# A decoder layer on one core: the order of the first weight loads against x, eight warm-up products in place of eleven, and two steps of the M product in front of the rows' turn

## The chip, the cores and the metric

The kernel runs on one core of a Trainium2 chip. The metric is the device time of one execution in microseconds. The engines are TensorE (PE; its weight loads are shown apart as PEld), VectorE (DVE), ScalarE (ACT), GpSimd (POOL) and SyncE (SP), which here only issues the DMAs, all into one queue and in the order of the program.

## The reference

The inputs are x (8, 100, 512), a context (8, 722, 512), a mask and nine weight matrices. A layer has three stages, each added to x:

```python
x = x + scan(layernorm(x))       # g, v, d = h Wg^T + bg, h Wv^T + bv, h Wd^T + bd
                                 # h_t = a_t h_{t-1} + sigmoid(g) tanh(v), a = 0.001 + 0.998 sigmoid(d)
x = x + cross_attention(layernorm(x), ctx)   # q = h Wq^T, k = ctx Wk^T, v = ctx Wv^T, masked softmax
x = x + ffn(layernorm(x))        # 512 -> 2048 -> 512, silu gate, ternary weights, 8-bit activations
```

The queries and keys appear only in their product, q k^T = h (Wq^T Wk) ctx^T, so the kernel forms M = Wq^T Wk once and never forms the keys.

## The kernel before, in words

The 800 rows of x lie as seven tiles: six of 128 rows and a small one of 32. Tiles 0 to 2 make the first half (384 columns once transposed), tiles 3 to 6 the second. The program is written out by hand for each engine; semaphores order the engines among each other, and within an engine instructions run in the order of the code. There is no scheduler.

Precise products run as triples: each operand is split in a high part (made by ScalarE) and a low part (the rest, made by VectorE or GpSimd), and `mm3` (lines 627 to 629) issues three matmuls: low times high, high times low, high times high.

The opening part, up to some 20 us, works as follows.

- SyncE issues, in this order: tiles 0 to 2 of x (768 KB, semaphore `x_in[0]`, line 456), then four quarters of Wq and Wk (256 KB each, `qk_in[0]` to `qk_in[3]`, lines 460 and 461), then WgT, WvT and WdT (1 MB each, line 463), the other rows of x, the biases and the weights of the last stage.
- PE runs 11 constant products of the identity matrix (line 718, fp32, two passes each), whose result nobody reads. Then `m_product(k)` for k = 0 to 3 adds quarter k of M into the four banks 2 to 5. Quarter 0 is four plain fp32 matmuls (line 646, two passes each) straight from the loaded weights; quarters 1 to 3 are four triples each and wait for `qk_ready`, the low parts. `turn_rows(n)` transposes the normalised rows of tile n (line 637). The order is: m_product 0, m_product 1, turn rows 0 and 1, m_product 2, turn rows 2, m_product 3. Then `sru` forms the scan stage's three products for each of the four column groups and both halves (psS and bank, 384 columns wide for the first half).
- ScalarE makes the high parts of Wq and Wk (`qk_parts_hi`, line 1082) as each quarter lands, the high parts of the gate weights (line 1088), of the transposed rows (`rows_hi`, line 1073) and of M (line 1077). Later it does the tanh of the scan stage (line 1099) and the sums of absolute weights (line 1110).
- VectorE does the statistics of the layer norm (`ln_stats`, lines 1348 and 1350, one pair for each tile), the low parts of Wq and Wk (`qk_parts_lo`, line 1446), `normalise` (line 1357, into the two buffers hst), the low parts of the gate weights' first column group (line 1373), of the rows (`rows_lo`, line 1364) and of M (line 1368), and then the statistics and the scans of the following part (line 1399).
- GpSimd makes 1/sqrt(variance) out of the statistics (lines 556 and 558), and from 22 us on the other low parts of the gate weights (line 564).

In step j = 3 of the scan stage PE turns two scans and forms, in `weight_total(0)` (line 714), a total over the absolute sums that ScalarE wrote with line 1110. It waits there for `wabs`. SyncE waits for the last quarter of M (`m_mm`) before it issues the two loads raw_rest (line 476).

Of the kernel before, what the change touches and what calls it, by code (L numbers as in the profile page):

```python
# [21 lines left out]
def decoder_layer(nc, x, ctx_rows, ctx_cols, mask, WgT, bg, WvT, bv, WdT, bd, Wq, Wk, WxvT,  # L22
# [4 lines left out]
    KD = D // P  # L27
# [4 lines left out]
    SMALL = HB - 1  # L32
# [28 lines left out]
    with ExitStack() as ctx:  # L61
# [3 lines left out]
        def sem(name):  # L65
            return ctx.enter_context(nc.semaphore(name))
# [166 lines left out]
        x_in = [sem(f"x_in{h}") for h in range(2)]  # L233
# [167 lines left out]
        def turn_bank(n):  # L401

            return bank[6 + (n + n // NT) % 2]
# [36 lines left out]
        def cols_of(e):  # L440
            return slice(e * P, (e + 1) * P)

        def as_f32(t):
            return t.bitcast(F32)
# [5 lines left out]
        def _(sp):  # L450
# [3 lines left out]
            def load_x(t0, t1, done):  # L454
                full = x_rows[START[t0]:START[t1], :].rearrange("(t p) d -> p t d", p=P)
                sp.dma_start(x1[:, t0:t1, :], full).then_inc(done, 16)

            load_x(0, SMALL, x_in[0])
            for k in range(KD):
                sp.dma_start(w_q[:, k, :], Wq[cols_of(k), :]).then_inc(qk_in[k], 16)  # L460
                sp.dma_start(w_k[:, k, :], Wk[cols_of(k), :]).then_inc(qk_in[k], 16)
            for i, w in enumerate((WgT, WvT, WdT)):
# [158 lines left out]
        def _(pe):  # L621
            pe.wait_ge(consts, 2)

            def mm3(dst, w_hi, w_lo, x_hi, x_lo, start, stop):

                pe.matmul(dst, w_lo, x_hi, start=start, stop=False)  # L627
                pe.matmul(dst, w_hi, x_lo, start=False, stop=False)  # L628
                return pe.matmul(dst, w_hi, x_hi, start=False, stop=stop)  # L629

            def turn_rows(n):

                bk = turn_bank(n)
                w = ROWS[n % NT]
                pe.wait_ge(h_ready, n + 1)
                for k in range(KD):
                    t = pe.transpose(bk[:, k * w:(k + 1) * w], hst[n % 2][0:w, cols_of(k)], ident[0:w, 0:w])
                t.then_inc(h_turned, 1)

            def m_product(k):  # L640

                pe.wait_ge(*((qk_in[k], 32) if k == 0 else (qk_ready, 2 * k)))
                for t in range(KD):
                    if k == 0:
                        mm = pe.matmul(bankM[t][:, 0:D], w_q[:, k, cols_of(t)], w_k[:, k, :], start=True, stop=False)
                    else:
                        mm = mm3(bankM[t][:, 0:D], qk_hi[:, k - 1, 0, cols_of(t)], w_q_lo[:, k, cols_of(t)],
                                 qk_hi[:, k - 1, 1, :], w_k_lo[:, k, :], False, k == KD - 1)
                    if k == KD - 1:  # L650
                        mm.then_inc(m_mm, 1)
# [62 lines left out]
                pe.matmul(wall[m], ones[:, :], wsum[:, m, :], start=True, stop=True).then_inc(wall_ready, 1)  # L714

            for _ in range(11):
                pe.matmul(psT[:, 0:P], ident[:, :], ident[:, :], start=True, stop=True)
            m_product(0)
            m_product(1)  # L720
            turn_rows(0)
            turn_rows(1)
            m_product(2)
            pe.wait_ge(hT_ready, 1)
            turn_rows(2)
            m_product(3)
            pe.wait_ge(hT_ready, SMALL)
            for j in range(2 * KD - 1):
                if j == KD:
# [614 lines left out]
        def _(dve):  # L1344
            def ln_stats(n, b):

                rows, t, _ = piece(b)
                dve.bn_stats(stats[rows, b, :], x1[rows, t, :]).then_inc(st_step, 1)  # L1348
                dve.wait_ge(st_step, n + 1)
                dve.bn_aggr(mv[rows, b, :], stats[rows, b, :]).then_inc(mv_ready, 1)  # L1350

            def normalise(n):
                b = n % NT
                if n >= 2:
                    dve.wait_ge(h_turned, n - 1)
                rows, t, _ = piece(n)
                dve.tensor_scalar(hst[n % 2][rows, :], x1[rows, t, :], mv[rows, b, 0:1], rstd[rows, b:b + 1],  # L1357
                                  ALU.subtract, ALU.mult).then_inc(h_ready, 1)
# [84 lines left out]
            def qk_parts_lo(k):  # L1443
                for i, (lo, w) in enumerate(((w_q_lo, w_q), (w_k_lo, w_k))):
                    dve.wait_ge(qk_hi_ready, 2 * (k - 1) + i + 1)
                    dve.tensor_tensor(lo[:, k, :], w[:, k, :], as_f32(qk_hi[:, k - 1, i, :]), ALU.subtract).then_inc(qk_ready, 1)

            dve.wait_ge(id_zero, 6)
            dve.wait_ge(x_in[0], 16)
            for b in TILES[0]:  # L1450
                ln_stats(b, b)
            qk_parts_lo(1)
            dve.wait_ge(rstd_ready, 1)
            normalise(0)
            normalise(1)
            qk_parts_lo(2)
            qk_parts_lo(3)
            weights_lo(0, 0, 1)
            rows_lo(0)
# [484 lines left out]
```

## Time and profile before

| | us |
|---|---|
| median of 3 runs | 289.34 |
| lowest, highest | 289.21, 291.02 |
| the profiled execution's own time | 289.0 |
| its span, from the first to the last instruction | 286.9 |
| PE busy | 272.3 (95% of the span) |
| DVE, ACT, POOL busy | 216.1, 148.9, 101.1 |
| chain that ended last, by engine | PE 60%, DVE 18%, POOL 6%, ACT 6%, DMA 5% |
| HBM read | 44.66 MB |

The times of the trace are from the start of the span. What lies around the span is 289.0 - 286.9 = 2.1 us. A busy share is an average over stages with different limits; which engine sets the end in a stretch is read from the chain of waits, which is followed back from the last instruction.

### The profile page before, as it was taken

To read this page: it belongs to the slowest core of one execution; us is meant where nothing else is said; L and a number is where in the kernel's file an instruction comes from. 1 tells how busy PE (TensorE), PEld (TensorE's weight loads), DVE (VectorE), ACT (ScalarE), POOL (GpSimd) and SP (SyncE) were. 2 spreads that over 40 slices of the span, in tenths; PEclk is the share of its full clock that TensorE was granted. 3 is DMA by queue.
4 is the path that set the end of the run, shared out by engine and by line. 5 is a ranking of instruction groups with operands and counts; after the bars stand their busy time and mean duration, and the time that the engine had idled before them with its cause. 6 is when DMAs were issued, how large, how long until landed. Compare 5 with 4: busy or idle time off the path is not lost.

```text
span 286.9 us, 4110 instructions
## 1 busy us (share of the span) xinstructions
PE 272.3 (95%) x1469; PEld 196.8 (69%) x1480; DVE 216.1 (75%) x467; ACT 148.9 (52%) x235; POOL 101.1 (35%) x74
## 2 busy tenths in 40 slices
PE   6999998999999999999998999999999799999985
PEld 6689997999997694547455558658657447654444
DVE  2777898988976795604899796988795888647992
ACT  1557199920784433323455744853726733615661
POOL 1107650003002000005404882684393890824530
PEclk9999999999999999999999999999999999999999
DMA  6999991069069962538443226343538110000002
GB/s 240 391 370 418 319 409 57 1 237 347 3 206 335 368 243 60 185 112 280 158 165 103 42 100 226 86 142 119 190 106 266 43 49 0 0 11 28 0 1 75
DMA packets 23410, 46.57 MB, mean 162 GB/s; under 512 B 1354, under 2 KB 9802, under 8 KB 22366
## 3 DMA queue, kind: packets, MB, share of 16 engines
q1 hardware_dynamic: 23390, 46.31, 46.7%
q8 instruction: 12, 0.20, 0.3%
q14 instruction: 8, 0.07, 0.1%
HBM read 44.66 MB, written 1.64 MB: 161 GB/s over the span
## 4 chain that ended last, share of the span: by engine, by line
PE 60%; DVE 18%; POOL 6%; ACT 6%; DMA 5%; issue 3%; SPq 2%; ACTq 0%; DVEq 0%
PE bank L882 10%; PE bank L627 8%; PE bank L629 7%; PE bank L628 7%; PE bank L826 5%; DMA w_raw<-in_WdT 5%; PE psS L792 4%; PE psS L627 3%; PE psS L629 3%; PE psS L628 3%; POOL ctx_lo L580 3%; POOL ctxT_lo L571 2%; PE bank L942 2%; DVE hst L1357 2%; PE bank L956 1%
## 5 line engine op out<-in xcount | busy, mean ns | idle before, releaser
L571 POOL TENSOR_TENSOR ctxT_lo<-ctxT_raw,ctxT_hi 128x1448 fp32r<-128x1448 f32 (+1 forms) x10 | 33.3, 3329 | 57.3 <-ACT ctxT_hi L1148 57.3
L580 POOL TENSOR_TENSOR ctx_lo<-ctx_raw,ctx_hi 128x1536 fp32r<-128x1536 f32 (+2 forms) x14 | 34.1, 2458 | 12.5 <-ACT ctx_hi L1155 12.5
L1203 ACT ACTIVATE tt<-bank,col 128x512 f32<-128x512 f32 x23 | 15.8, 687 | 21.6 <-PE bank L882 18.3
L882 PE MATMUL bank<-w_up,h3T 128*128 128x512 bf16 x86 | 22.6, 379 | 0.1
L882 PE MATMUL bank<-w_gate,h3T 128*128 128x512 bf16 x84 | 22.1, 379 | 0.6 <-DVE hid L1635 0.4
L627 PE MATMUL bank<-hT_hi,w_lo 128*128 128x384 f32 (+1 forms) x64 | 22.5, 352 | 0.0
L629 PE MATMUL bank<-hT_hi,w_hi 128*128 128x384 f32 (+1 forms) x64 | 22.0, 344 | 0.0
L628 PE MATMUL bank<-hT_lo,w_hi 128*128 128x384 f32 (+1 forms) x64 | 21.9, 342 | 0.0
L556 POOL TENSOR_SCALAR veps<-mv 128x3 f32<-128x3 f32 (+1 forms) x4 | 2.1, 520 | 51.5 <-DVE mv L1350 51.5
L1187 ACT ACTIVATE ys<-bank,col 100x512 f32<-100x512 f32 x8 | 5.5, 686 | 25.8 <-PE bank L629 19.8
L564 POOL TENSOR_TENSOR w_lo<-w_raw,w_hi 128x512 fp32r<-128x512 f32 x9 | 12.4, 1406 | 17.6 <-ACT w_hi L1088 17.6
L942 PE MATMUL bank<-w_down,hidT 128*128 128x512 bf16 x75 | 17.5, 379 | 1.1 <-ACT hidT L1230 0.9
L1148 ACT ACTIVATE ctxT_hi<-ctxT_raw 128x1448 fp32r<-128x1448 f32 (+1 forms) x10 | 14.1, 1407 | 5.2 <-DMA ctxT_raw<-in_ctx_cols 5.2
L882 PEld LDWEIGHTS bank<-w_gate,h3T 128*128 128x128 bf16 x88 | 8.2, 97 | 11.7 <-DVE hid L1635 1.6
L882 PEld LDWEIGHTS bank<-w_up,h3T 128*128 128x128 bf16 x88 | 8.6, 98 | 10.2
L627 PE MATMUL psS<-ctxT_hi,qs_lo 128*100 128x362 f32 (+1 forms) x40 | 14.5, 363 | 0.8 <-POOL ctxT_lo L571 0.8
L1535 DVE TENSOR_TENSOR yT_lo<-bank,yT_hi 128x400 fp32r<-128x400 f32 (+6 forms) x14 | 5.9, 419 | 12.0 <-ACT yT_hi L1194 12.0
L1155 ACT ACTIVATE ctx_hi<-ctx_raw 128x1536 fp32r<-128x1536 f32 (+2 forms) x15 | 14.9, 1059 | 0.0
L942 PEld LDWEIGHTS bank<-w_down,hidT 128*128 128x128 bf16 x80 | 7.5, 98 | 8.8 <-issue 1.2
L1348 DVE BATCH_NORM_STATS2 stats<-x 128x6 f32<-128x512 f32 (+1 forms) x14 | 9.3, 666 | 5.5 <-DMA x<-in_x 5.4
L628 PE MATMUL psS<-ctxT_lo,qs_hi 128*100 128x362 f32 (+1 forms) x40 | 13.1, 327 | 0.0
L629 PE MATMUL psS<-ctxT_hi,qs_hi 128*100 128x362 f32 (+1 forms) x40 | 13.1, 327 | 0.0
(232 smaller groups left out, 761.8 us busy)
## 6 DMA issues: line engine op xcount, KB each, us to landing
ctx_raw<-in_ctx_rows SPq DMA_DIRECT2D x7, 1280.0 KB
ctxT_raw<-in_ctx_cols SPq DMA_DIRECT2D x7, 724.0 KB, 4.6
ctxT_raw<-in_ctx_cols SPq DMA_DIRECT2D x7, 720.0 KB, 8.8
raw<-in_w_gateT SPq DMA_DIRECT2D x1, 4096.0 KB, 20.4
raw<-in_w_downT SPq DMA_DIRECT2D x1, 4096.0 KB, 15.0
w_down<-in_w_upT SPq DMA_DIRECT2D x2, 1024.0 KB, 20.5
raw_rest<-in_w_upT SPq DMA_DIRECT2D x2, 1024.0 KB, 24.6
x<-in_x SPq DMA_DIRECT2D x2, 768.0 KB, 8.0
```

Source lines behind the costliest of these rows:

```text
L564: pool.tensor_tensor(w_lo[:, i, :, cols_of(e)], w_raw[:, i, :, cols_of(e)], as_f32(w_hi[:, i, :, cols_of(e)]), ALU.subtract).then_inc(w_re ...
L571: pool.tensor_tensor(ctxT_lo[:, :, t0:t1], ctxT_raw[:, :, t0:t1], as_f32(ctxT_hi[:, :, t0:t1]), ALU.subtract).then_inc(ctxT_ready[hf], 1)
L580: pool.tensor_tensor(ctx_lo[par][0:r, j0:j1, :], ctx_raw[par][0:r, j0:j1, :], as_f32(ctx_hi[0:r, j0:j1, :]), ALU.subtract).then_inc(ctx_re ...
L627: pe.matmul(dst, w_lo, x_hi, start=start, stop=False)
L628: pe.matmul(dst, w_hi, x_lo, start=False, stop=False)
L629: return pe.matmul(dst, w_hi, x_hi, start=False, stop=stop)
L826: mm = pe.matmul(psY[0:S, :], PT_whole[0:r, j, :], ctx_whole[b][0:r, j, :], start=(j == 0), stop=(j == TT - 1))
L882: mm = pe.matmul(gu_bank(f, c)[i][0:n, :], h3T[f % 2][:, k, 0:n], w[:, k, c * 512:(c + 1) * 512], start=(k == 0), stop=(k == KD - 1))
L942: mm = pe.matmul(to[0:n, :], hidT[:, i, 0:n], w_down[:, i, :], start=(i == 0), stop=(i == KI - 1))
L1148: act.activation(ctxT_hi[:, :, t0:t1], ctxT_raw[:, :, t0:t1], ACT.Copy).then_inc(ctxT_hi_ready[hf], 1)
L1155: act.activation(ctx_hi[0:r, j0:j1, :], ctx_raw[b % 2][0:r, j0:j1, :], ACT.Copy).then_inc(ctx_hi_ready, 1)
L1203: act.activation(tt[c % 2][:, :], gu_bank(f, c)[0], ACT.Tanh, scale=sg[par]).then_inc(t_ready, NC if f == SMALL else 1)
```

## The change

On SyncE the load of x's first tiles moves behind the second quarter of Wq and Wk. On PE three of eleven constant products go, the third quarter of M comes in front of the turns of rows 0 and 1, and the last quarter is cut in two, banks 2 and 3 ahead of the turn of rows 2, banks 4 and 5 behind it. On VectorE the low parts of quarter 1 come ahead of the statistics, and those of quarter 2 ahead of the wait for GpSimd's result and of the first two normalisations.

```diff
-            load_x(0, SMALL, x_in[0])
             for k in range(KD):
+                if k == KD // 2:
+                    load_x(0, SMALL, x_in[0])
                 sp.dma_start(w_q[:, k, :], Wq[cols_of(k), :]).then_inc(qk_in[k], 16)
                 sp.dma_start(w_k[:, k, :], Wk[cols_of(k), :]).then_inc(qk_in[k], 16)
...
-            def m_product(k):
+            def m_product(k, t0=0, t1=KD):
...
-                for t in range(KD):
+                for t in range(t0, t1):
...
-            for _ in range(11):
+            for _ in range(8):
                 pe.matmul(psT[:, 0:P], ident[:, :], ident[:, :], start=True, stop=True)
             m_product(0)
             m_product(1)
+            m_product(2)
             turn_rows(0)
             turn_rows(1)
-            m_product(2)
+            m_product(3, 0, KD // 2)
             pe.wait_ge(hT_ready, 1)
             turn_rows(2)
-            m_product(3)
+            m_product(3, KD // 2, KD)
             pe.wait_ge(hT_ready, SMALL)
...
             dve.wait_ge(id_zero, 6)
+            qk_parts_lo(1)
             dve.wait_ge(x_in[0], 16)
             for b in TILES[0]:
                 ln_stats(b, b)
-            qk_parts_lo(1)
+            qk_parts_lo(2)
             dve.wait_ge(rstd_ready, 1)
             normalise(0)
             normalise(1)
-            qk_parts_lo(2)
             qk_parts_lo(3)
             weights_lo(0, 0, 1)
             rows_lo(0)
```

Line numbers of the changed kernel are one higher on PE and two higher on ScalarE and VectorE.

What SyncE issues first, before: x1 is the tile of x, w_q and w_k the quarters of Wq and Wk (a number at the end of a name is that of a buffer).

```order
L456 DMA x1<-in_x 128x3x512
L460 DMA w_q_50<-in_Wq 128x512
L461 DMA w_k_51<-in_Wk 128x512
L460 DMA w_q_50<-in_Wq 128x512
L461 DMA w_k_51<-in_Wk 128x512
L460 DMA w_q_50<-in_Wq 128x512
```

And now:

```order
L461 DMA w_q_50<-in_Wq 128x512
L462 DMA w_k_51<-in_Wk 128x512
L461 DMA w_q_50<-in_Wq 128x512
L462 DMA w_k_51<-in_Wk 128x512
L456 DMA x1<-in_x 128x3x512
L461 DMA w_q_50<-in_Wq 128x512
```

The load of x has moved from the first place to the fifth; the loads up to the second w_k together carry the same bytes.

What PE has around the first turns, before: hst0 and hst1 are the normalised rows, bank2 to bank5 hold M, bank6 and bank7 the turned rows.

```order
L627 MATMUL bank5<-qk_hi_63,w_q_lo_52 128x512
L628 MATMUL bank5<-w_k_lo_53,qk_hi_63 128x512
L629 MATMUL bank5<-qk_hi_63 128x512
L637 MATMUL bank6<-ident,hst0_68 128x128 [waits h_ready]
L637 MATMUL bank6<-ident,hst0_68 128x128 x3
L637 MATMUL bank7<-ident,hst1_69 128x128 [waits h_ready]
L637 MATMUL bank7<-ident,hst1_69 128x128 x3
L627 MATMUL bank2<-qk_hi_63,w_q_lo_52 128x512 [waits qk_ready]
L628 MATMUL bank2<-w_k_lo_53,qk_hi_63 128x512
L629 MATMUL bank2<-qk_hi_63 128x512
```

And now, at the same turns:

```order
L628 MATMUL bank5<-qk_hi_63,w_q_lo_52 128x512
L629 MATMUL bank5<-w_k_lo_53,qk_hi_63 128x512
L630 MATMUL bank5<-qk_hi_63 128x512
L638 MATMUL bank6<-ident,hst0_68 128x128 [waits h_ready]
L638 MATMUL bank6<-ident,hst0_68 128x128 x3
L638 MATMUL bank7<-ident,hst1_69 128x128 [waits h_ready]
L638 MATMUL bank7<-ident,hst1_69 128x128 x3
L628 MATMUL bank2<-qk_hi_63,w_q_lo_52 128x512 [waits qk_ready]
L629 MATMUL bank2<-w_k_lo_53,qk_hi_63 128x512
L630 MATMUL bank2<-qk_hi_63 128x512
```

In front of the turns now stand the triples of quarter 2, behind them those of quarter 3.

PE around the turn of rows 2, before:

```order
L627 MATMUL bank5<-qk_hi_63,w_q_lo_52 128x512
L628 MATMUL bank5<-w_k_lo_53,qk_hi_63 128x512
L629 MATMUL bank5<-qk_hi_63 128x512
L637 MATMUL bank6<-ident,hst0_68 128x128 [waits h_ready,hT_ready]
L637 MATMUL bank6<-ident,hst0_68 128x128 x3
L627 MATMUL bank2<-qk_hi_63,w_q_lo_52 128x512 [waits qk_ready]
L628 MATMUL bank2<-w_k_lo_53,qk_hi_63 128x512
L629 MATMUL bank2<-qk_hi_63 128x512
L627 MATMUL bank3<-qk_hi_63,w_q_lo_52 128x512
L628 MATMUL bank3<-w_k_lo_53,qk_hi_63 128x512
L629 MATMUL bank3<-qk_hi_63 128x512
```

And now:

```order
L628 MATMUL bank3<-qk_hi_63,w_q_lo_52 128x512
L629 MATMUL bank3<-w_k_lo_53,qk_hi_63 128x512
L630 MATMUL bank3<-qk_hi_63 128x512
L638 MATMUL bank6<-ident,hst0_68 128x128 [waits h_ready,hT_ready]
L638 MATMUL bank6<-ident,hst0_68 128x128 x3
L628 MATMUL bank4<-qk_hi_63,w_q_lo_52 128x512 [waits qk_ready]
L629 MATMUL bank4<-w_k_lo_53,qk_hi_63 128x512
L630 MATMUL bank4<-qk_hi_63 128x512
L628 MATMUL bank5<-qk_hi_63,w_q_lo_52 128x512
L629 MATMUL bank5<-w_k_lo_53,qk_hi_63 128x512
L630 MATMUL bank5<-qk_hi_63 128x512
```

Two of the last quarter's four banks moved ahead of the turn.

What VectorE has first, before: stats and mv are the statistics, w_q_lo and w_k_lo the low parts.

```order
L1348 BN_STATS stats<-x1 128x6 [waits x_in0,id_zero]
L1350 BN_AGGR mv<-stats 128x2 [waits st_step]
L1348 BN_STATS stats<-x1 128x6
L1350 BN_AGGR mv<-stats 128x2 [waits st_step]
L1348 BN_STATS stats<-x1 128x6
L1350 BN_AGGR mv<-stats 128x2 [waits st_step]
L1446 TENSOR_TENSOR w_q_lo_52<-w_q_50,qk_hi_63 128x512 [waits qk_hi_ready]
L1446 TENSOR_TENSOR w_k_lo_53<-w_k_51,qk_hi_63 128x512 [waits qk_hi_ready]
L1357 TENSOR_SCALAR hst0_68<-x1,mv,rstd 128x512 [waits rstd_ready]
L1357 TENSOR_SCALAR hst1_69<-x1,mv,rstd 128x512
L1446 TENSOR_TENSOR w_q_lo_52<-w_q_50,qk_hi_63 128x512 [waits qk_hi_ready]
L1446 TENSOR_TENSOR w_k_lo_53<-w_k_51,qk_hi_63 128x512 [waits qk_hi_ready]
```

And now:

```order
L1448 TENSOR_TENSOR w_q_lo_52<-w_q_50,qk_hi_63 128x512 [waits qk_hi_ready,id_zero]
L1448 TENSOR_TENSOR w_k_lo_53<-w_k_51,qk_hi_63 128x512 [waits qk_hi_ready]
L1350 BN_STATS stats<-x1 128x6 [waits x_in0]
L1352 BN_AGGR mv<-stats 128x2 [waits st_step]
L1350 BN_STATS stats<-x1 128x6
L1352 BN_AGGR mv<-stats 128x2 [waits st_step]
L1350 BN_STATS stats<-x1 128x6
L1352 BN_AGGR mv<-stats 128x2 [waits st_step]
L1448 TENSOR_TENSOR w_q_lo_52<-w_q_50,qk_hi_63 128x512 [waits qk_hi_ready]
L1448 TENSOR_TENSOR w_k_lo_53<-w_k_51,qk_hi_63 128x512 [waits qk_hi_ready]
L1359 TENSOR_SCALAR hst0_68<-x1,mv,rstd 128x512 [waits rstd_ready]
L1359 TENSOR_SCALAR hst1_69<-x1,mv,rstd 128x512
```

One pair of low parts has moved ahead of everything that needs x, and one ahead of the normalisations; the third pair keeps its place.

## Rows read from the trace of the kernel before

**Rows 1.** The chain of waits, core 0, stretch 0 to 50 us: start us, us, what
```profile
6.38 13.06 DMA w_raw<-in_WdT
...
19.46 0.64 ACT w_hi L1088
...
20.82 2.39 DVE M_lo L1368 x4
...
28.70 2.94 DVE hst L1357 x2
...
44.76 1.90 ACT w_gate L1110 x2
...
46.70 0.39 PE bank L714 x2
```

**Rows 2.** Waits of PE, whole span: us in total, times, longest us
```profile
PE bank L859 <- DVE q3i L1608: 2.2, 2, 1.8
...
PE bank L714 <- ACT w_gate L1110: 1.4, 1, 1.4
```

**Rows 3.** Timeline of the DMA issues on SyncE: start us, us, engine line op
```profile
0.72 0.43 SPq L456 DMA_DIRECT2D x<-in_x  x1
...
2.68 0.57 SPq L461 DMA_DIRECT2D w_k<-in_Wk  x1
```

**Rows 4.** Busy time by stretch, all engines, PEclk, DMA share and GB/s
```profile
2.00:3.00 1.00, 0.82 (x4) 0.83 (x5) 0.00 (x0) 0.00 (x1) 0.12 (x1) 1.00 0.24 78
10.00:12.00 2.00, 2.00 (x8) 1.41 (x8) 2.00 (x5) 1.80 (x4) 0.00 (x0) 1.00 1.04 387
```

**Rows 5.** Timeline of ScalarE: start us, us, operation, tiles, shapes [idle before <-releaser]
```profile
8.30 0.63 ACT L1082 ACTIVATE qk_hi<-w_q 128x512 fp32r<-128x512 f32 x1 [6.30 <-DMA w_k<-in_Wk]
...
9.65 0.63 ACT L1082 ACTIVATE qk_hi<-w_q 128x512 fp32r<-128x512 f32 x1 [0.20 <-DMA w_k<-in_Wk]
...
17.46 0.60 ACT L1073 ACTIVATE hT_hi<-bank 128x512 fp32r<-128x512 f32 x1 [0.39 <-PE bank L637]
```

**Rows 6.** Timeline of VectorE (DVE), same columns
```profile
5.43 0.69 DVE L1348 BATCH_NORM_STATS2 stats<-x 128x6 f32<-128x512 f32 x1 [5.43 <-DMA x<-in_x]
...
7.75 0.18 DVE L1350 BATCH_NORM_AGGREGATE mv<-stats 128x2 f32<-128x6 f32 x1
...
18.09 0.69 DVE L1364 TENSOR_TENSOR hT_lo<-bank,hT_hi 128x512 fp32r<-128x512 f32 x1 [0.30 <-ACT hT_hi L1073]
...
37.61 1.37 DVE L1357 TENSOR_SCALAR hst<-x,mv,rstd 128x512 f32<-128x512 f32 x1
```

**Rows 7.** Timeline of PE, same columns
```profile
2.17 4.28 PE L718 MATMUL bank<-ident 128*128 128x128 f32 x22 [2.17 <-POOL ident_b L550]
6.72 3.70 PE L646 MATMUL bank<-w_k,w_q 128*128 128x512 f32 x8 [0.26 <-DMA w_k<-in_Wk]
10.31 0.50 PE L627 MATMUL bank<-qk_hi,w_q_lo 128*128 128x512 f32 x1
...
13.21 1.04 PE L637 MATMUL bank<-ident,hst 128*128 128x128 f32 x8
14.00 0.48 PE L627 MATMUL bank<-qk_hi,w_q_lo 128*128 128x512 f32 x1
...
16.82 0.60 PE L637 MATMUL bank<-ident,hst 128*128 128x128 f32 x4
...
20.02 0.33 PE L627 MATMUL psS<-hT_hi,w_lo 128*128 128x384 f32 x1
...
32.63 1.02 PE L637 MATMUL bank<-ident,hst 32*128 32x32 f32 x8
...
39.74 1.03 PE L637 MATMUL bank<-ident,hst 128*128 128x128 f32 x8
```

**Rows 8.** Timeline of GpSimd (POOL), same columns
```profile
8.35 0.89 POOL L558 TENSOR_TENSOR rstd<-veps,minus_half 128x3 f32<-128x3 f32 x1
```

**Rows 9.** The page: TensorE clock in tenths of full, 40 equal slices
```profile
PEclk9999999999999999999999999999999999999999
```

## The prediction

> **What bounds the kernel now.** The first view to read is the page's busy shares, and they mislead here: PE is busy for 95% of the span, so whatever frees PE seems worth its full size. The second is the chain of waits, cut to the stretch in which the change lies, up to 50 us [rows 1]. The reader is to see that no step of PE stands in it before 46.70. It runs over the load of the third gate weight WdT, which is ready at 19.46 and waits for no engine, only for the bytes queued ahead of it. Then come ScalarE's high part, VectorE's low parts of M up to 23.2, the statistics and GpSimd's root, two normalisations (28.70, 2.94 us), the first scans on VectorE, tanh and absolute sums on ScalarE (44.76, 1.90 us), and only then PE's total at line 714, at 46.70. The third view says the same from PE's side: over the whole run PE waits 1.4 us at line 714 for ScalarE, one of its two longest waits inside the program [rows 2]. So in the opening PE is early, by 1.4 us at the place where it meets the chain. From 46.70 on the instructions are the same in both kernels.
>
> **The change part by part.** I follow each lane to the point where it meets this chain.
>
> *The loads.* The issue of x moves from 0.72 to about the 2.7 us at which the fourth weight load was issued [rows 3]. All loads go through one queue in order, and what lies ahead of x, x itself and the two quarters hold the same bytes as before. From 3 us on they flow evenly, at 387 GB/s between 10 and 12 us [rows 4]. In the trace the second quarter is there at 8.30 and the third at 9.65 [rows 5]: 1.35 us for 512 KB. x, 768 KB, takes 1.5 times that, 2.0 us. So now x is there at 8.3 instead of 5.43 [rows 6], the second quarter at 8.3 - 2.0 = 6.3, the first at 6.3 - 1.35 = 4.9, and everything behind, WdT at 19.46 among it, stays where it was: 0. The one unknown is how the queue starts up. Between 2 and 3 us it moved 78 GB/s [rows 4], a fifth of its later rate, with x the first in it. If two small loads start it better, up to 0.8 us of that stretch could be won, and all later loads would land earlier by as much; if x's larger load was the better start, and each small load leaves a gap behind, I bound the loss by the issue of one load, 0.5 us [rows 3]. I take 0, since most bytes ahead of WdT travel at the even rate either way.
>
> *PE.* The 11 constant products take 4.28 us, 0.39 each; then the first quarter waits 0.26 us for its data and starts at 6.72 [rows 7]. Eight take 3.1 us at that mean, so they end at 5.3. The first ones are slower than the last: a pass of 128 columns takes 4.28/22 = 0.195 us there, one of 512 columns in the next row 3.70/8 = 0.46, where a quarter of that would be 0.12. At twice 0.12 for all 16 passes they end at 5.9. I take 5.6. The data are there at 4.9, so the first quarter starts at 5.6, 1.1 us earlier. It takes 10.31 - 6.72 = 3.6, to 9.2. The second quarter needs its low parts, which came 2.0 us after landing (8.30 to 10.31), now 8.3, so PE does not wait; 2.9 us, to 12.1. The third quarter needs the low parts that VectorE makes behind the statistics: x at 8.3, statistics 7.93 - 5.43 = 2.5 [rows 6], to 10.8, then two subtractions of 0.6 to 0.7, to 12.1. This is even with PE. 2.8 us, to 15.0. Two turns 0.8, to 15.8; half the last quarter 1.4, to 17.2; the turn of rows 2 starts at about 17.4, as its normalised rows wait for the turned rows 0 to be copied away; the other half, to 19.2. Before, PE was there at 20.02 [rows 7]. PE's lead at the scan stage is 0.8 us (between 0.5 and 1.1).
>
> *The rows.* What now comes late is x. GpSimd's root is done at 9.24 [rows 8], 1.3 us after the statistics' end, now 12.1; the rows are normalised by 13.1, and the low parts of the last quarter are ready by 14.4, before PE turns rows 0 at 15.0. The third turn moves from 16.82 to 17.4. Its high part starts 0.64 us after the turn and its low part 0.63 us after that (17.46 and 18.09), and ends 0.7 later [rows 5 to 7]: 19.4 instead of 18.8. Behind it in VectorE's order stands the low part of the third gate weight, a step of the chain, which can't start before 19.46 + 0.64 = 20.1 [rows 1]. The cover is 0.7 us wide, so the cost is 0; each microsecond by which the rows come later than that would shift the whole chain.
>
> *Behind it.* With its lead of 0.8, PE is at rows 3 and 4 at 31.8 instead of 32.63 and at rows 5 and 6 at 38.9 instead of 39.74 [rows 7]. The normalised rows for these are ready at 28.70 + 2.94 = 31.6 [rows 1] and at 37.61 + 1.37 = 39.0 [rows 6], the last needed 0.4 after 38.9. Both are just in time, so PE keeps its lead, and spends it at line 714: the wait there grows from 1.4 to 2.2 us. ScalarE gets some products earlier, but its steps in the chain wait for VectorE's scans or for the load. SyncE's loads of raw_rest go out up to 0.4 us earlier behind `m_mm`, for a use after 46.7.
>
> **The sum.** Loads 0, chain 0, PE -0.8 with 0.8 given back at line 714: 0 against the profiled execution's 289.0 (span 286.9 and 2.1 around it). The median is 0.3 above that execution, so 289.3. About 1%, 2.9 us, is what a measurement of this kernel can tell from no change.
>
> **The rivals.**
>
> *A, the lead is carried to the end.* PE is the bound, as its 95% say, and 0.8 to 1.1 us off its opening come off the time: 288.2 to 288.5. For it: from 46.70 on the chain is mostly PE's. Against it: rows 1 and 2, by which PE would only wait longer. It holds only if the chain up to 46.70 has more slack than the trace infers.
>
> *B, the queue starts better.* All landings come 0.4 to 0.8 us earlier, and the whole chain with them: 288.5 to 288.9. For it: the slow stretch of 2 to 3 us [rows 4]. Against it: that may be the queue's own start, whatever comes first.
>
> *C, the rows come late: slower.* VectorE reaches the third gate weight's low part after 20.1. Place: the third `rows_lo`. It decides once the rows slip by 0.7 us more than I count. The likeliest cause is the clock: with three constant products fewer, part of the first quarter could run at the pace of the early constant products, half of the later one. If the whole quarter did, it would take 3.6 us longer, and 3.6 - 0.7 = 2.9 us would reach the chain: 292.2. If a third of it did, 1.2 - 0.7 = 0.5: 289.8. For it: x's margin is the thinnest of the opening, and the third quarter's low parts are even with PE. Against it: there is no gap between the constant products and the first quarter, so PE has done as much by 6.72 as before. The Trainium skill says of this (TensorE: Matmul & The Clock Gate, Part 1: The HAM clock gate) that the full clock comes after sustained activity, counted in time and not in matmuls, and that the moment varies from run to run; by that rule products that do real work warm the array as well as the dropped ones, and the 0 stands. The trace agrees as far as it goes: it shows the slower early passes.
>
 Against it: after its longest wait, 1.8 us [rows 2], the page's clock row stays at nine tenths or more of full in all 40 slices [rows 9], and 2.2 is little more. The same section of the Trainium skill has idle stretches bring the low clock back; by it a longer wait is the riskier one, and the trace shows none of 2.2 us.
>
> **How the numbers follow.** The forecast (PE's lead given back) 0.66, A 0.11, B 0.12, C 0.08, D 0.03. The forecast's own range is 289.3 with 0.6 on both sides, for the scatter of the times before. To it come A and B below and the mild part of C above, and three runs of the kernel before reached 291.0 once: 288.0 to 290.5. Faster by over 1% would need 2.9 us, more than A and B together: 0.03. Slower by over 1% is C at its worst or C and D: 0.04. Within 1%: 0.93.
>
> **What would show it.** Right: x is ready at 8.3 and WdT at 19.5; PE begins the first quarter at 5.6 and the scan stage at 19.2; the third `rows_lo` ends before 20.1; the total at line 714 is still at 46.7, and the wait ahead of it is 2.2 us; the span is 286.9 within 0.4. Wrong: line 714 moves with WdT (B), moves by PE's lead while WdT stays (A), VectorE's low part of the third gate weight starts past 20.2 (C), or products after 46.7 take twice as long (D).

## The result and the profile after

| | before | after |
|---|---|---|
| median of 22 runs, us | 289.28 | 291.27 |
| lowest, highest | 288.89, 291.55 | 289.56, 292.84 |
| ratio of the times, 95% interval | | 1.0057 [1.0043, 1.0072] |
| profiled execution, its span | 289.0, 286.9 | 292.76, 290.9 |
| line 714 (715 after) starts at, us | 46.70 | 48.53 |

(The last line is the start of PE's total over the absolute weights in the one profiled execution, where the opening chain meets PE.) The change costs about 2 us, 0.6%; the forecast was no change, and 291.27 lies past the range. The 22 executions fall in two groups: in 11 the mean granted clock of TensorE is 1.0, median 290.37; in the other 11 it is 0.994, median 291.91. So half of the executions keep the full clock and still lie 1.1 us above before at their median (289.56 to 291.26), and the other half lie 1.5 us above those. The profiled execution is of the second group and shows both.

*The loads.* ScalarE's timeline after, at the second and the third quarter and at the third gate weight:

```profile
6.97 0.63 ACT L1084 ACTIVATE qk_hi<-w_q 128x512 fp32r<-128x512 f32 x1 [4.97 <-DMA w_k<-in_Wk]
...
11.28 0.63 ACT L1084 ACTIVATE qk_hi<-w_q 128x512 fp32r<-128x512 f32 x1 [3.16 <-DMA w_k<-in_Wk]
...
21.31 0.63 ACT L1090 ACTIVATE w_hi<-w_raw 128x512 fp32r<-128x512 f32 x1 [0.93 <-DMA w_raw<-in_WdT]
```

The third quarter, taken up at 9.65 before [rows 5], is there only at 11.28, and WdT at 21.31 instead of 19.46 [rows 1]: everything behind the first two quarters lands 1.6 to 1.9 us late. The busy time by stretch after, with the granted clock, the DMA engines' share and their rate (GB/s) in the last three columns:

```profile
2.00:3.00 1.00, 0.83 (x4) 0.83 (x5) 0.00 (x0) 0.00 (x0) 0.12 (x1) 1.00 0.80 256
...
4.00:5.00 1.00, 1.00 (x7) 1.00 (x6) 0.00 (x0) 0.00 (x0) 0.00 (x0) 1.00 0.99 272
5.00:6.00 1.00, 1.00 (x6) 1.00 (x6) 0.00 (x0) 0.00 (x0) 0.00 (x0) 1.00 0.45 164
...
10.00:12.00 2.00, 2.00 (x10) 1.46 (x9) 1.93 (x5) 0.72 (x2) 0.00 (x0) 1.00 1.06 400
```

The stream starts better than before (256 GB/s between 2 and 3 us against 78 [rows 4]), but between 5 and 6 us, where it should run at its even rate, the 16 engines are busy for 45% and move 164 GB/s. A low share beside a low rate means engines without work. Between 4 and 5 us the rate is low too (272 GB/s, 383 before) at a share of 0.99, so there the packets take longer. The same columns for the first 10 us, before and then after:

```profile
0.00:10.00 10.00, 7.57 (x30) 5.53 (x30) 3.43 (x8) 2.78 (x4) 2.49 (x14) 1.00 0.77 284
```

```profile
0.00:10.00 10.00, 7.83 (x25) 5.41 (x25) 1.37 (x3) 2.44 (x3) 1.35 (x12) 1.00 0.71 248
```

The changed kernel has moved 0.36 MB less by then, which is 0.9 us at the even rate. The loads land 1.6 to 1.9 us late, so the missing bytes account for about half of it; the rest isn't explained by these rates. SyncE wasn't what was late: it had issued x by 3.00, as its timeline shows, and the third quarter's two loads by 4.01:

```profile
2.57 0.43 SPq L456 DMA_DIRECT2D x<-in_x  x1
```

*The rows.* VectorE after, at x, at the low part of rows 2 and at the low part of the third gate weight:

```profile
9.93 0.69 DVE L1350 BATCH_NORM_STATS2 stats<-x 128x6 f32<-128x512 f32 x1 [0.92 <-DMA x<-in_x]
...
20.42 0.69 DVE L1366 TENSOR_TENSOR hT_lo<-bank,hT_hi 128x512 fp32r<-128x512 f32 x1 [0.25 <-ACT hT_hi L1075]
21.98 0.69 DVE L1375 TENSOR_TENSOR w_lo<-w_raw,w_hi 128x512 fp32r<-128x512 f32 x1 [0.87 <-ACT w_hi L1090]
```

x is there at 9.93, 1.6 past the 8.3 of the forecast. Rows 2 end at 21.11; the gate weight's low part follows at 21.98 and waits for ScalarE, which waits for the load. The load is last by 0.9 us: it is the load that moved the chain in this execution. PE's timeline of the opening:

```profile
2.17 3.78 PE L719 MATMUL bank<-ident 128*128 128x128 f32 x16 [2.17 <-POOL ident_b L551]
5.75 4.78 PE L647 MATMUL bank<-w_k,w_q 128*128 128x512 f32 x8
...
13.66 0.50 PE L628 MATMUL bank<-qk_hi,w_q_lo 128*128 128x512 f32 x1 [0.37 <-DVE w_k_lo L1448]
...
16.56 1.04 PE L638 MATMUL bank<-ident,hst 128*128 128x128 f32 x8
...
19.12 0.63 PE L638 MATMUL bank<-ident,hst 128*128 128x128 f32 x4
...
21.16 0.44 PE L628 MATMUL psS<-hT_hi,w_lo 128*128 128x384 f32 x1
```

The first quarter starts at 5.75, 0.97 ahead of before [rows 7], but takes 4.78 us instead of 3.70, at half pace in its first part. (The pace of the opening is read from the durations: the granted clock's column says 1.00 there, also where a pass takes twice as long.) The third quarter waits 0.37 us for VectorE. PE enters the scan stage 1.1 us behind the kernel before.

*The clock.* PE's two longest waits inside the program, and the clock by stretch:

```profile
PE bank L861 <- DVE q3i L1610: 2.2, 2, 1.8
...
PE bank L715 <- ACT w_gate L1112: 2.0, 1, 2.0
```

```profile
47.00:50.00 3.00, 1.47 (x7) 1.30 (x8) 2.41 (x9) 3.00 (x3) 0.00 (x0) 0.85 0.04 14
50.00:60.00 10.00, 10.00 (x50) 9.89 (x50) 9.76 (x15) 8.58 (x13) 0.00 (x0) 0.88 0.00 1
```

The wait at the total has grown from 1.4 [rows 2] to 2.0 us, and right behind it the granted clock is 0.85 of full and then 0.88, where before it was full in every slice [rows 9]. PE's timeline there, and then the turn of scans in the kernel before:

```profile
48.53 0.39 PE L715 MATMUL bank<-wsum,ones 128*128 128x4 f32 x2 [2.01 <-ACT w_gate L1112]
...
49.71 0.53 PE L629 MATMUL bank<-hT_lo,w_hi 128*128 128x384 f32 x1
50.03 0.53 PE L630 MATMUL bank<-hT_hi,w_hi 128*128 128x384 f32 x1
...
52.56 0.34 PE L629 MATMUL bank<-hT_lo,w_hi 128*128 128x384 f32 x1
52.73 0.34 PE L630 MATMUL bank<-hT_hi,w_hi 128*128 128x384 f32 x1
52.91 0.49 PE L693 MATMUL bank<-ident,scanT 128*128 128x128 f32 x3
```

```profile
49.59 0.49 PE L692 MATMUL bank<-ident,scanT 128*128 128x128 f32 x3
```

Matmuls of 384 columns follow each other every 0.32 us until 52.3, then every 0.17: the lower level, 1.2 GHz, and then 2.4 (the mean granted clock from 49 to 52 us is 0.51). The turn of scans at 52.91 was at 49.59 before, 3.32 earlier, of which 1.83 were there at the total; the fall cost 1.49. Of the 4.0 us between the two spans 0.7 arise later, 0.4 of them at PE's line 840 (839 before, at 114.66 us), where most runs below lose 0.1 to 0.4 too; this was not followed up.

### The profile page after: what moved, and what is told of

Its sections match the earlier page's. It is cut to its first block, busy times and chain, and to the rows that moved or that the text cites. A ratio compares the mean times of both kernels' runs of the same rounds, so it can differ in the third digit from the quotient of the medians.

```text
span 290.9 us, 4098 instructions
## 1 busy us (share of the span) xinstructions
PE 274.8 (94%) x1463; PEld 197.9 (68%) x1474; DVE 216.2 (74%) x467; ACT 149.0 (51%) x235; POOL 101.8 (35%) x74
## 4 chain that ended last, share of the span: by engine, by line
PE 37%; DVE 11%; POOL 6%; DMA 4%; issue 4%; ACT 3%; ACTq 0%; DVEq 0%
PE bank L884 9%; DMA wx_raw<-in_WxvT 4%; PE bank L628 4%; PE bank L828 3%; PE bank L630 3%; PE bank L629 3%; POOL ctx_lo L581 3%; POOL ctxT_lo L572 2%; PE bank L944 2%; PE psS L628 2%; PE psS L794 2%; PE psS L629 2%; PE psS L630 2%; PE bank L958 1%; PE bank L932 1%
## 5 line engine op out<-in xcount | busy, mean ns | idle before, releaser
L628 PE MATMUL bank<-hT_hi,w_lo 128*128 128x384 f32 (+1 forms) x64 | 23.3, 364 | 0.0
L884 PE MATMUL bank<-w_up,h3T 128*128 128x512 bf16 x86 | 22.6, 379 | 0.1
L630 PE MATMUL bank<-hT_hi,w_hi 128*128 128x384 f32 (+1 forms) x64 | 22.6, 352 | 0.0
L629 PE MATMUL bank<-hT_lo,w_hi 128*128 128x384 f32 (+1 forms) x64 | 22.5, 351 | 0.0
L1359 DVE TENSOR_SCALAR hst<-x,mv,rstd 128x512 f32<-128x512 f32 (+1 forms) x14 | 10.1, 735 | 4.3 <-POOL rstd L559 4.3
```

The costliest lines, as they stand in the source:

```text
L884: mm = pe.matmul(gu_bank(f, c)[i][0:n, :], h3T[f % 2][:, k, 0:n], w[:, k, c * 512:(c + 1) * 512], start=(k == 0), stop=(k == KD - 1))
```

## The experiments

Each comes with its median and its ratio to the kernel before. "Low clock" counts the executions with a mean granted clock of 0.994 or less. The time of line 714 is that of the same instruction wherever its line number differs.

| run | median | ratio [95%] | low clock | line 714 at | span less that |
|---|---|---|---|---|---|
| before | 289.28 | | 4 of 73 beside the runs below | 46.70 | 240.2 |
| after | 291.27 | 1.0057 [1.0043, 1.0072] | 11 of 22 | 48.53 | 242.4 |
| e1 loads only | 292.2 | 1.0100 [1.0068, 1.0131] | 4 of 6 | 48.21 | 240.4 |
| e2 x first | 290.74 | 1.0053 [1.0039, 1.0066] | 0 of 6 | 49.10 | 240.6 |
| e3 after, filled | 290.42 | 1.0030 [1.0014, 1.0046] | 0 of 10 | 46.93 | 240.7 |
| e4 eight only | 289.43 | 1.0006 [0.9991, 1.0021] | 1 of 12 | 47.18 | 240.5 |
| e5 big loads | 289.83 | 1.0022 [1.0001, 1.0043] | 2 of 12 | 46.44 | 240.5 |
| e6 x split | 290.16 | 1.0032 [1.0012, 1.0052] | 2 of 12 | 46.97 | 241.1 |
| e7 x first, eleven | 290.46 | 1.0037 [1.0025, 1.0048] | 0 of 12 | 47.70 | 240.8 |
| e8 before, filled | 289.42 | 1.0000 [0.9988, 1.0012] | 0 of 12 | 46.86 | 240.4 |
| e9 big loads, filled | 289.67 | 1.0010 [0.9998, 1.0022] | 0 of 11 | 47.07 | 240.7 |
| e10 after, eleven | 290.76 | 1.0045 [1.0030, 1.0060] | 0 of 6 | 47.61 | 240.5 |

The last column is the key to the rest. Behind line 714 every profiled execution takes 240.2 to 241.1 us, except the one whose clock fell there. So what an edit does to the opening is read from where line 714 stands. Two things blur it. With the wait filled (e3, e8, e9) the total starts 0.08 to 0.25 us behind ScalarE's last sum instead of 0.05, so up to 0.2 us of its place is the filling's own. And each place is that of one execution.

The share of low clocks in the kernel before isn't steady either: beside the runs below it is 4 of 73, with times of 290.83 to 291.29, but of the 22 executions in the table of the result four took 290.98 or more, and their clocks aren't on record.

**e1, the order of the loads alone**

```diff
 # the kernel before
-            load_x(0, SMALL, x_in[0])
             for k in range(KD):
+                if k == KD // 2:
+                    load_x(0, SMALL, x_in[0])
```

> The kernel before with the changed order of loads alone (x behind the second quarter of Wq and Wk). Theory L (the order of the loads starves the queue at its start, and the whole opening chain moves with WdT): in the changed kernel x was ready at 9.93 and WdT at 21.3 instead of 19.46, and line 714 moved from 46.70 to 48.53. So here WdT comes at 20.4 to 21.4, line 714 moves by as much, and the time is 290.2 to 291.2. Theory R (the order on VectorE and PE makes the rows late and moves the chain; the loads are not to blame): WdT at 19.5, 289.3.

Slower, by even more than the whole change: line 714 moved by 1.51, as theory L had it, but the median, 292.2, lies above the 291.2 it allowed, since four of six executions had a low clock. In the old order VectorE makes the low parts of the second quarter behind the statistics, which need x; x is there at 9.46, and PE waits 2.0 us between its first two quarters, as the waits of PE in its profile say:

```profile
PE bank L628 <- DVE w_k_lo L1447: 2.0, 1, 2.0
```

(In the row: us in total, times, longest us.) WdT is taken up at 20.79, and not when it lands but when ScalarE comes to it; VectorE's low part of it starts at 21.53 right behind that of rows 2. So here the late x moves the chain, by way of the rows. At the total PE waits for 0.3 us at most, yet four of six executions had a low clock, one of them 0.988, twice the loss of the others. The wait between the quarters is the only long one between the start and the total, but the profiled execution kept its clock, so where the others lost theirs isn't shown.

**e2, the changed kernel with x first**

```diff
 # the changed kernel
+            load_x(0, SMALL, x_in[0])
             for k in range(KD):
-                if k == KD // 2:
-                    load_x(0, SMALL, x_in[0])
```

> The changed kernel with the load of x back in the first place, all else as changed (eight constant products, new order on PE and VectorE). Theory L: WdT is back at 19.5 and line 714 at 46.7; PE's first quarter waits for its data until 6.7, so its lead is gone; 289.3, and few or no executions with a granted clock under 1. Theory R: the time stays at 290.4 or above. Theory W (three constant products fewer are what costs, by a later full clock): 290 or above, and the first quarter at half pace takes over 4.5 us.

Theory L can't be the only cause of a late chain: with the loads back (the third quarter was taken up at 9.69, as before) line 714 stands at 49.10, later than ever. PE's timeline in this run, and then VectorE's at the low part of rows 2 and at that of the third gate weight:

```profile
2.18 3.78 PE L718 MATMUL bank<-ident 128*128 128x128 f32 x16 [2.18 <-POOL ident_b L550]
6.90 5.93 PE L646 MATMUL bank<-w_k,w_q 128*128 128x512 f32 x8 [0.94 <-DMA w_k<-in_Wk]
...
18.15 1.04 PE L637 MATMUL bank<-ident,hst 128*128 128x128 f32 x8
```

```profile
22.00 0.69 DVE L1365 TENSOR_TENSOR hT_lo<-bank,hT_hi 128x512 fp32r<-128x512 f32 x1 [0.25 <-ACT hT_hi L1074]
22.61 0.68 DVE L1374 TENSOR_TENSOR w_lo<-w_raw,w_hi 128x512 fp32r<-128x512 f32 x1
```

The eight constant products end 0.94 us before the data, and behind this gap the first quarter takes 5.93 us, mostly at half pace. The second and the third quarter then still stand in front of the turn of rows 0, which begins at 18.15 instead of 13.21. The low part of rows 2 ends past 22.6, and the third gate weight's low part follows without a wait at 22.61, 2.5 us late. This is rival C of the prediction, by the place it names. Which of order and products does it, e4 and e7 tell.

**e3, the wait at the total filled**

```diff
 # the changed kernel, step j = 3 of the scan stage
                     turn_scan(1)
+                    for _ in range(8):
+                        pe.matmul(bank[5][:, 256:256 + P], ident[:, :], ident[:, :], start=True, stop=True)
                     weight_total(0)
```

> The changed kernel with eight constant products ahead of the total over the absolute weights (line 715 there), in the wait of 2.0 us. They write columns of bank 5 that nobody reads. Theory C (the long wait ahead of that total makes the granted clock fall, in about half of the executions, 11 of 22, at 291.9 against 290.4 for the rest): no execution has a granted clock of 0.994, and the median comes down to 290.4 with a highest time under 291.5. Rival (the fall has another cause, or the filling delays the chain): the share of executions with a low clock stays near one half, or the time is over 291.

As theory C had it: none of 10 with a low clock, 290.42, the highest 290.96. The fall is worth 0.85 us of the median and goes with the wait; other executions taken beside these still lost their clock, four of six in e1. Its profile shows the changed kernel's loads once more. ScalarE's timeline has WdT taken up at 19.68, and line 714 stands at 46.93:

```profile
19.68 0.63 ACT L1092 ACTIVATE w_hi<-w_raw 128x512 fp32r<-128x512 f32 x1 [0.52 <-DMA w_raw<-in_WdT]
```

The same order of loads thus gave 21.31 and 19.68 in two executions. The stream's loss varies from one execution to the next.

**e4, eight constant products alone**

```diff
 # the kernel before
-            for _ in range(11):
+            for _ in range(8):
```

> The kernel before with eight constant products in place of eleven, nothing else. Theory L: PE then waits for the first quarter (there at 6.72) for about 1.1 us instead of 0.26 and nothing moves behind: 289.3. Theory W: the full clock comes later, after the first quarter has begun (in the changed kernel its four matmuls took 4.2 us instead of 3.6), and the time is 289.8 or more.

PE's timeline in this run at the first quarter:

```profile
6.80 5.62 PE L646 MATMUL bank<-w_k,w_q 128*128 128x512 f32 x8 [0.84 <-DMA w_k<-in_Wk]
```

Theory W's mechanism is there, its price isn't: the first quarter takes 5.62 us instead of 3.70, but the median doesn't differ from before, and line 714 is at 47.18. In the order of before the rows are turned one quarter earlier, and their cover takes most of the 1.9 us.

**e5, the head of the queue in larger loads**

```diff
 # the changed kernel
+                if k == 0:
+                    for dst, src in ((w_q, Wq), (w_k, Wk)):
+                        sp.dma_start(dst[:, 0:2, :], src[0:2 * P, :].rearrange("(k p) e -> p k e", p=P)).then_inc(qk_in[0], 16)
+                    continue
+                if k == 1:
+                    continue
...
-                act.wait_ge(qk_in[k], 32)
+                act.wait_ge(qk_in[0 if k == 1 else k], 32)
```

> The changed kernel with its first four weight loads of 256 KB merged into two of 512 KB (two quarters each), x still behind them. In the profiles of the kernels with x third so far, x was ready at 9.93 and 9.46, and the gate weight WgT was taken up at 15.35, 14.76 and 13.90, against 13.72 to 13.80 in those with x first. Theory S (small loads at the head of the queue leave its 16 engines short of work): with larger ones the stream keeps its pace, x is ready by 8.6 and WgT by 14.0, and the time drops by 0.4 to 1 us to some 290.3 to 290.9, the fall of the clock at line 715 being left. Rival (x in a later place is late whatever the size of the loads ahead): WgT past 14.4 and 291.2.

ScalarE's timeline in this run, at quarters 2 and 3 and at the first and third gate weight:

```profile
5.97 0.63 ACT L1090 ACTIVATE qk_hi<-w_q 128x512 fp32r<-128x512 f32 x1 [3.96 <-DMA w_k<-in_Wk]
...
9.42 0.63 ACT L1090 ACTIVATE qk_hi<-w_q 128x512 fp32r<-128x512 f32 x1 [2.30 <-DMA w_k<-in_Wk]
...
13.49 0.64 ACT L1096 ACTIVATE w_hi<-w_raw 128x512 fp32r<-128x512 f32 x1 [1.56 <-DMA w_raw<-in_WgT]
...
19.22 0.63 ACT L1096 ACTIVATE w_hi<-w_raw 128x512 fp32r<-128x512 f32 x1 [0.20 <-DMA w_raw<-in_WdT]
```

Theory S holds. With the same bytes in the same order, x still behind two quarters, but in two loads instead of four, WgT is taken up at 13.49 and WdT at 19.22, a little ahead of before. The median drops by 1.4 us, more than the 1 us expected. Not all of that is the stream: only 2 of 12 executions had a low clock, and among those at the full clock the median goes from 290.37 to 289.79, by 0.6 us.

**e6, x first in three small loads**

```diff
 # the kernel before
-            load_x(0, SMALL, x_in[0])
+            for t in range(SMALL):
+                load_x(t, t + 1, x_in[0])
...
-            dve.wait_ge(x_in[0], 16)
+            dve.wait_ge(x_in[0], 48)
```

> The kernel before with x's first load of 768 KB cut into three of 256 KB, still first. Theory S: a head of small loads alone is enough; WgT is taken up past 14.2 in the profile or the times scatter upward, median 289.8 or more. Rival (only the order counts): 289.3 as before, WgT at 13.7.

The median, 290.16, is as theory S had it. The profile shows a smaller loss than S expected: WgT at 14.09, 0.4 later than before, and not past 14.2. Line 714 is late by 0.27, and so is all of PE's work up to 112 us; 0.5 us more arise at 114.66 and 0.2 at 154.72, places that moved in other runs too (by 0 to 0.4 and 0.1 to 0.2). So a head of small loads makes the stream late whatever it carries, less with three of x than with four of weights, but how much of the median's 0.95 us comes from the opening isn't shown.

**e7, x first and eleven products: the order alone**

```diff
 # the changed kernel: the loads as in e2, and
-            for _ in range(8):
+            for _ in range(11):
```

> The changed kernel with x first and with eleven constant products: what is left of the change is the order on PE and VectorE. With eight products this was 290.74, the first quarter of M took 5.9 us and the turn of rows 0 began at 18.15. Theory O (the third quarter in front of the turns by itself makes the rows late): first quarter from 6.7 at full pace, turn of rows 0 at 16.0, the low part of rows 2 ends at 20.6 to 20.9, so the low part of the third gate weight starts 0.5 to 0.8 after the 20.13 of before, line 714 at 47.2 to 47.5, 289.8 to 290.1. Rival W (only the late full clock made them late): 289.3.

PE's timeline at the first quarter and the turns, and VectorE's at the first statistics and at the same two low parts as in e2:

```profile
6.70 3.70 PE L646 MATMUL bank<-w_k,w_q 128*128 128x512 f32 x8
...
16.79 1.03 PE L637 MATMUL bank<-ident,hst 128*128 128x128 f32 x8
...
19.35 0.63 PE L637 MATMUL bank<-ident,hst 128*128 128x128 f32 x4
```

```profile
10.20 0.69 DVE L1349 BATCH_NORM_STATS2 stats<-x 128x6 f32<-128x512 f32 x1
...
20.64 0.69 DVE L1365 TENSOR_TENSOR hT_lo<-bank,hT_hi 128x512 fp32r<-128x512 f32 x1 [0.24 <-ACT hT_hi L1074]
21.25 0.68 DVE L1374 TENSOR_TENSOR w_lo<-w_raw,w_hi 128x512 fp32r<-128x512 f32 x1
```

Theory O, by somewhat more than expected. The first quarter runs at full pace (3.70), yet with the third quarter in front the turn of rows 0 begins at 16.79, and the low part of rows 2 pushes that of the gate weight from 20.13 to 21.25. Line 714 moves by 1.00, the time by 0.37%. So the new order on PE and VectorE is a cost of its own where x comes first. Which of the two engines makes it isn't separated: VectorE, with the low parts in front, begins the statistics at 10.20 instead of 5.43, which makes the third quarter wait 0.57 us on PE, and PE then turns rows 0 at 16.79, 1.1 us after VectorE is through with the first two normalisations (15.66).

**e8, the kernel before with its own wait filled**

```diff
 # the kernel before: as in e3, with
+                    for _ in range(6):
```

> The kernel before with six constant products ahead of the total at line 714, where PE waits 1.4 us. Of 21 executions of the kernel before beside the last four kernels, two took over 291. Theory C (a fall of the clock after that wait is what makes them slow): none over 290, median 289.2. Rival: some over 290.5 all the same, or the median over 289.5 because the six products delay the total.

No gain: none of 12 over 289.82, where before has a high one now and then (4 of 73 with a low clock), but the median, 289.42, is no better than that of before, and was expected at 289.2. With 4 of 73 unfilled, none of 12 is no proof that the filling removes them here.

**e9, both repairs**

```diff
 # e5, and as in e3 with
+                    for _ in range(6):
```

> The changed kernel with both repairs: the first four weight loads merged into two of 512 KB, and six constant products ahead of the total over the absolute weights. If the starved queue (S) and the fall of the clock (C) are all that the change costs, the time is that of the kernel before within 0.2%, 289.0 to 289.8, with no execution at a granted clock of 0.994. If a third cost is left (the rows' lateness, by the order on PE and VectorE), the median is 290 or more with line 715 past 47.0.

289.67, ratio 1.0010, no low clock. Each repair was worth part of the way; together they bring the changed kernel back to within 0.2% of the kernel before. Line 714 at 47.07 in the profile is 0.4 late, just past the 47.0 at which a third cost was to show, though the median stayed under 290. VectorE's timeline, at the low part of rows 2 and at that of the third gate weight:

```profile
19.80 0.69 DVE L1374 TENSOR_TENSOR hT_lo<-bank,hT_hi 128x512 fp32r<-128x512 f32 x1 [0.24 <-ACT hT_hi L1083]
20.41 0.68 DVE L1383 TENSOR_TENSOR w_lo<-w_raw,w_hi 128x512 fp32r<-128x512 f32 x1
```

The gate weight's low part starts without a wait behind that of the rows, 0.28 us later than before (20.13). So the third cost is there and small; 0.2 us of the 0.4 are the filling. The change keeps its earlier first quarter (5.94) and still gains nothing.

**e10, the changed kernel with eleven products**

```diff
-            for _ in range(8):
+            for _ in range(11):
```

> The changed kernel with eleven constant products in place of eight, nothing else undone. Theory W (the three products matter): the first quarter of M runs at full pace throughout, but it starts at 6.5 to 7.0 in place of 5.7; median under 290.9. Theories S and C (loads and the clock after the wait): the three products matter little; PE reaches the total later by up to 1 us, so it waits less there, fewer than half of the executions have a granted clock of 0.994, and the rest lie at 290.0 to 290.8.

PE's timeline in this run at the first quarter and at the total:

```profile
6.29 3.60 PE L647 MATMUL bank<-w_k,w_q 128*128 128x512 f32 x8
...
47.61 0.39 PE L715 MATMUL bank<-wsum,ones 128*128 128x4 f32 x2 [1.79 <-ACT w_gate L1112]
```

The first quarter starts at 6.29 and takes 3.6 us. 290.76 lies within theory W's bound, and it doesn't refute S and C, though three of its six executions, all at the full clock, lie above the 290.8 that these allowed; it doesn't tell them apart. None of six had a low clock after a profiled wait of 1.79 us. At a share of one half that would happen once in 64 times, so the share is probably lower here, as S and C had it, but six are few.

None of the versions beats the kernel before.

## Why the prediction was wrong, point by point

- **What bounds.** Right, and it carried all that followed: PE's place in the chain begins at line 714, and an earlier PE there only waits. In the table no edit that helped PE's opening moved the time down, and e9, with its stream mended, ends within 0.2% of before.
- **The loads: the step that failed.** "I take 0, since most bytes ahead of WdT travel at the even rate either way", with 0.5 us as the bound of the loss. WdT came 1.85 us late in the profile of the changed kernel, 0.2 in e3 and 0.9 in e10 (20.39). I had seen the slow start and priced the gap between two issues, when the danger was behind the head: with four small loads there, the engines moved 272, 164 and 262 GB/s in the three microseconds from 4 to 7. Rival B had the sign of this backwards: the start was better, the stream worse.
- **PE.** The start, 5.75 against 5.6, was right, and so was "there is no gap between the constant products and the first quarter". The 3.6 us put for that quarter was too little: it took 4.78, since the half pace of the constant products went on into it, and with x late the third quarter waited. The lead of 0.8 us became a lag of 1.1.
- **The rows.** The place was named right (the low part of rows 2 ahead of the third gate weight's), and the cover of 0.7 us was thin. In the profile after, rows 2 were 2.3 us late (20.42 against 18.09 [rows 6]), and only a load that was late too hid it. With the loads on time, e7 and e2 ran through it by 1.1 and 2.5 us.
- **Behind it: right by luck.** The wait at line 714 was forecast at 2.2 us, 0.8 more than before because PE would come 0.8 earlier, to a total still at 46.7. It was 2.0, but PE came 1.2 us later than before (46.5 against 45.3) to a total that had moved by 1.8. The number agrees, the mechanism doesn't.
- **Rival D: under-rated.** It had a chance of 0.03 and 2.1 us; it happened in 11 of 22 executions, by their granted clock, for 1.5 us (where in the kernel, the one profile and e3 show). The argument against it was that a wait of 1.8 us had cost nothing. But that was one wait in one execution, and the kernel before, with 1.4 us at this place, had already reached 291.02 in one of three runs. The rule of the Trainium skill (TensorE: Matmul & The Clock Gate, Part 1: The HAM clock gate) that idle stretches bring the low clock back agrees with e3: 11 of 22 with the wait of 2.0 us, none of 10 with it filled.
- **The sum.** Measured +2.0: the late chain (loads, at times rows) 1.1, by the executions at the full clock, and 0.85 for the clock, by e3. The forecast had both terms at 0. The change did stay within 1% of the time, as forecast at 0.93, but not for the forecast's reasons.

## What to carry to other kernels

Where a stretch waits for a load, first ask what a reordering does to the stream itself: put a large load at the head of the queue, or merge small ones, before moving anything by need. An engine that arrives early at a wait may pay for it afterwards, when the wait is long enough for its clock to fall; filling the wait of 2.0 us here brought 0.85 us, filling that of 1.4 us nothing that could be measured, so the first thing is not to lengthen such a wait. And read scatter in the times of before: the one high run in three, 291.02, is as high as the executions of before that had a low clock (290.83 to 291.29).

## What the runs showed of the hardware that was not expected

- The size of the first loads mattered more than their order. The first gate weight, which ScalarE takes up when it lands in every run, came at 13.90 to 15.35 in the four kernels with four weight loads of 256 KB ahead (e3, e10, e1, after), at 14.09 with x in three of 256 KB (e6), and at 13.49 to 13.80 in the seven whose first load has 512 or 768 KB, whatever the order. What inside the queue runs short was not tried.
- With the wait at the total filled, none of 33 executions had a low clock (e3, e8, e9). Unfilled, the share rises with the wait seen in the profile, but not cleanly: 0.95 and 1.0 us (e7, e2) none of 18, 1.3 and 1.4 us (e5, before) 2 of 12 and 4 of 73, 2.0 us (after) 11 of 22, yet 0.8 us (e6) 2 of 12 and 1.8 us (e10) none of 6. The waits are those of one execution each, and where the executions of e1 and e6 lost their clock wasn't seen. With 0.3 us of wait there at most, e4 has 1 of 12 and e1 4 of 6, so this wait is probably not the only place of a fall. How the share depends on the wait stays open.
- With eight products and a gap of 0.8 to 0.9 us behind them the first quarter took 5.6 and 5.9 us (e4, e2); with eight and no gap 3.9 to 4.8 (e5, e3, e9, after); with eleven 3.6 to 4.2 (e10, before, e7, e8, e1, e6). The moment at which the pace doubles varies between executions of the same opening: the eleven products took 4.28 us in the kernel before and 5.07 in e8.
